# A decoder layer with quantized cross attention: turned probabilities copied as 32-bit words, and reordered steps in the value projection and the feed-forward

## The diff under test

The turned integers are copied out of PSUM as 32-bit words (two 16-bit integers each) instead of being converted, and read by TensorE as float16; the factor 2^24 goes into the scaling of the output. ScalarE copies quarters 0, 1 and 3, VectorE quarter 2. Steps of the value projection, of the first slots, of the key projection's prologue and of the exponential's table are reordered. In the feed-forward the square root comes before the scaling of the down weights, GpSimd's clips wait for the rounded inputs, the butterflies have three stages, the Hadamard matmuls have 256 columns and two steps of accumulation, and ScalarE scales one half of the second block to units. Cut to its core:

```diff
...
-        pT = at(o_pt, [32, P], BF16)
+
+
+        pT = at(o_pt, [32, P], F16)
+        pT_words = at(o_pt, [16 * P], I32)
 
         kT = at(o_kt, [H, STEPS, P], BF16)
-        vI = at(o_vi, [32, P], BF16)
+        vI = at(o_vi, [32, P], F16)
...
-            for stage in range(4):
+
+            for stage in range(3):
                 src, dst = tt[stage % 2], tt[(stage + 1) % 2]
-                a, b = (m[:, t, :].rearrange("p (n two m w) -> p n two m w", two=2, m=1 << stage, w=P)
+                a, b = (m[:, t, :].rearrange("p (n two m w) -> p n two m w", two=2, m=2 << stage, w=P)
                         for m in (src, dst))
                 if stage:
-                    eng.wait_ge(mark, 8 * t + 2 * stage)
+                    eng.wait_ge(mark, 6 * t + 2 * stage)
...
+        def pT_stored(u, q):
+
+            return (tdve, u + 1) if q == 2 else (tact, 3 * u + (1, 2, None, 3)[q])
+
+        def pT_quarter(q):
+            return pT_words[:, q * SCW // 2:(q + 1) * SCW // 2]
...
-                project_values(g, j, i, range(KC))
+                project_values(g, j, i, range(KC - 1))
                 if i == 1:
                     turn_scales()
+                project_values(g, j, i, range(KC - 1, KC))
...
-                for g, j, bank in steps[:2] if s == 0 else []:
+                for g, j, bank in steps[:1] if s == 0 else []:
                     project_values(g, j, bank, range(KC))
...
+                for g, j, bank in steps[1:2] if s == 0 else []:
+                    project_values(g, j, bank, range(KC))
...
-                if half == 0:
+                if half == 0 and group:
                     turn_values(group, 0)
                 if prev:
                     turn_p(s - 1, 0)
@@ -693,9 +714,11 @@
                 if late:
                     values(s - 2, 3)
                 if half == 0:
-                    turn_values(group, 1)
+                    turn_values(group, 1 if group else 0)
                 if prev:
                     turn_p(s - 1, 1)
+                if s == 1:
+                    turn_values(group, 1)
...
-            pe.wait_ge(xie, QT)
             for n in range(QT * 4):
                 t, c = n // 4, n % 4
+                if n == 0:
+                    pe.wait_ge(xie, 1)
+                elif n == 3:
+                    pe.wait_ge(xie, QT)
...
-                    last = pe.matmul(ps[:, 6 + n % 2, b * P:(b + 1) * P], uT[:, n % 2, b, :], had_sb,
-                                     start=True, stop=True)
+
+                    last = pe.matmul(ps[:, 6 + n % 2, b // 2 * N:(b // 2 + 1) * N], uT[:, n % 2, b, :],
+                                     had_sb[:, b % 2 * P:(b % 2 + 2) * P], start=(b % 2 == 0), stop=(b % 2 == 1))
...
-                dve.tensor_copy(pT[:, 8 * q:8 * q + 8, :].rearrange("p a b -> p (a b)"),
-                                ps[:, turn_bank["p", u, q], :].bitcast(I16)).then_inc(tdve, 1)
+                dve.tensor_copy(pT_quarter(q), ps[:, turn_bank["p", u, q], :].bitcast(I32)).then_inc(tdve, 1)
...
-                dve.tensor_scalar(o_all[:, t, h * HD:(h + 1) * HD], ps[:, 6, 0:HD], rinv[:, u:u + 1], None,
-                                  ALU.mult).then_inc(pvu, 1)
+                dve.tensor_scalar(o_all[:, t, h * HD:(h + 1) * HD], ps[:, 6, 0:HD], rinv[:, u:u + 1], F16_UNIT,
+                                  ALU.mult, ALU.mult).then_inc(pvu, 1)
...
-                if j == 1:
-                    round_queries()
                 key_evacuate(j - 1, 0)
                 key_max(j - 1, 0)
                 key_scale(j - 1, 0)
                 key_inverse(j - 1, 0)
                 key_units(j - 1, 0)
+                if j == 1:
+                    round_queries()
...
-                if half == 0:
-                    for g, j, _ in last[-2:]:
+                if half == 0 and s > 1:
+                    for g, j, _ in last:
                         max_values(g, j)
                     scale_values(group)
                 if now:
                     scale_scores(s, 1)
+                if s == 1:
+                    for g, j, _ in last[2:]:
+                        max_values(g, j)
+                    scale_values(group)
                 if late:
                     store_pT(s - 2, 2)
                 if half == 1:
                     store_values(group, 2)
                 if now:
                     scale_scores(s, 2)
-                if late:
-                    store_pT(s - 2, 3)
...
+            variance(x1, residual2)
             dve.wait_ge(wdm, 1)
             link(dve.tensor_reduce(wmean[:, 2:3], ps[:, 4, N:N + 4], AX, ALU.add))
             mean_of(2, wmean[:, 2:3])
             dve.sem_inc(wdsc, 1)
-            layernorm(x1, xn3, 2, residual2)
+            normalize(x1, xn3, 2)
...
+                cuts = (0, 2, 4) if t == 0 else (0, 2, 3, 4)
+                for n, (lo, hi) in enumerate(zip(cuts, cuts[1:])):
+                    dve.wait_ge(ye, 4 * t + hi)
+                    ins = dve.tensor_reduce(apart[:, t, n:n + 1], y_sb[:, t, lo * 512:hi * 512],
                                             AX, ALU.max, apply_absolute_value=True)
                 link(ins)
-                link(dve.tensor_reduce(amax[:, t:t + 1], ahalf[:, t, :], AX, ALU.max))
+                link(dve.tensor_reduce(amax[:, t:t + 1], apart[:, t, 0:len(cuts) - 1], AX, ALU.max))
                 scales_of(slice(t, t + 1))
-                link(to_units(y_sb[:, t, :], t))
+                dve.sem_inc(asc, 1)
                 for half in range(2):
                     part = slice(half * I // 2, (half + 1) * I // 2)
+                    if half and t:
+                        dve.wait_ge(yun, 1)
+                    else:
+                        link(dve.tensor_scalar(y_sb[:, t, part], y_sb[:, t, part], ascale[:, t:t + 1], MAGIC,
+                                               ALU.mult, ALU.add))
                     clip(ti[:, t, part], y_sb[:, t, part]).then_inc(tis, 1)
...
+            pool.wait_ge(wum, 1)
             for k in range(4):
                 pool.wait_ge(wdch, k + 1)
                 pool.tensor_scalar(wd32[k], wd32[k], MAGIC + 1.0, MAGIC - 1.0, ALU.min, ALU.max).then_inc(wdclip, 1)
...
-                act.activation(pT[:, 8 * q:8 * q + 8, :].rearrange("p a b -> p (a b)"),
-                               ps[:, turn_bank["p", u, q], :].bitcast(I16), ACT.Copy).then_inc(tact, 1)
+                act.activation(pT_quarter(q), ps[:, turn_bank["p", u, q], :].bitcast(I32), ACT.Copy).then_inc(tact, 1)
...
+            bound(2)
             store_projected_queries()
-            bound(2)
...
+            act.activation(exp_table[:, :], id32[:, 0:1], ACT.Exp)
+            store_scales()
...
                 if s == 0:
-                    for g, j, bank in steps:
+                    for g, j, bank in steps[:2]:
                         store_projected_values(g, j, bank)
                 if prev:
                     exponentials(s - 1)
+                if s == 1:
+                    for g, j, bank in value_steps(0)[2:]:
+                        store_projected_values(g, j, bank)
+                if 0 <= s - 2 < UNITS:
+                    store_pT(s - 2, 3)
...
-            scale_down(0)
-            scale_down(1)
             std(2)
-            scale_down(2)
-            scale_down(3)
+            for k in range(3):
+                scale_down(k)
             act.activation(junk[:, 0:1], ones[:, 0:1], ACT.Silu).then_inc(achain, 1)
             act.wait_ge(achain, 1)
             for t in range(QT):
                 act.wait_ge(xit, t + 1)
                 act.activation(xiT[:, :, t * P:(t + 1) * P],
-                               ps[:, 4 + t, :].bitcast(BF16)[:, 0:D].rearrange("p (k a) -> p k a", k=KC),
+                               ps[:, 4 + 3 * t, :].bitcast(BF16)[:, 0:D].rearrange("p (k a) -> p k a", k=KC),
                                ACT.Copy).then_inc(xie, 1)
+            scale_down(3)
...
+                if t:
+                    act.wait_ge(asc, t + 1)
+                    act.activation(y_sb[:, t, I // 2:], y_sb[:, t, I // 2:], ACT.Identity, scale=ascale[:, t:t + 1],
+                                   bias=magic[:, 0:1]).then_inc(yun, 1)
...
-    return dict(ident=eye, rotate=rotate, cosT=np.ascontiguousarray(cos), sinT=np.ascontiguousarray(sin), had=had)
+    return dict(ident=eye, rotate=rotate, cosT=np.ascontiguousarray(cos), sinT=np.ascontiguousarray(sin),
+                had=np.concatenate([had, had, -had], 1))
...
```

More of the change, by code:

```diff
@@ L12 @@
 I16 = mybir.dt.int16
+I32 = mybir.dt.int32
 ALU = mybir.AluOpType
@@ L36 @@
 LN255 = math.log(255.0)
+F16_UNIT = 2.0 ** 24
 RING = 5
@@ L151, in build @@
         rinv = small([UNITS])
+        exp_table = small([1])
         ps = es.enter_context(nc.psum_tensor("ps", [P, 8, 512], F32))
@@ L223, in build @@
         ones = at(rest + 10752, [P])
-        had_sb = at(rest + 11264, [P])
+        had_sb = at(rest + 8192, [3 * P])
         xi = at(rest + 11776, [QT, D], BF16)
@@ L250, in build @@
```

(44 more changed lines are left out.)

## The program it belongs to

```python
# 1 cross attention: 16 heads of 32, 4096 context tokens
q = fq_sym((ln(x) @ Wq + bq) / sqrt(32), axis=-1)      # 127 steps a head and row
k = fq_sym(cond @ Wk + bk, axis=-1)
v = fq_sym(cond @ Wv + bv, axis=tokens)
attn = fq_unsigned(softmax(q @ k.T), axis=-1)          # round(x / (max/255)), 0..255
x = x + (attn @ v) @ Wp + bp
# 2 latent attention: 16 heads of 128 (+64 with rope), 256 tokens
x = x + softmax((q2 @ k2.T) / sqrt(128)) @ v2 @ W_O
# 3 feed-forward, weights ternary, activations 8 bit
h = silu(bitlinear(ln(x), w_gate)) * bitlinear(ln(x), w_up)      # 2048 wide
x = x + bitlinear(fwht(h), w_down)                     # Walsh-Hadamard of length 2048, / sqrt(2048)
```

## Where the time went without the edit

| | us |
|---|---|
| time, median of 3 (637.55 to 642.52) | 640.27 |
| profiled execution: time / span | 637.43 / 635.6 |
| busy: TensorE, VectorE, ScalarE, GpSimd | 546.7, 483.3, 372.1, 36.9 |
| 200 to 250 (cross attention): TensorE, VectorE, ScalarE busy | 44.95, 47.29, 43.15 |
| exponentials: first and last start | 146.7, 379.9 |
| VectorE copy of a turned quarter (128x1024 int16 to bf16) | 0.69 |
| 240.25 to 247.35: idle gaps of VectorE; wait of TensorE for the exponential's end | 0.17; 0.48 |
| four fp32 Hadamard matmuls of 128 columns | 0.89 |
| two scalings of a quarter of the down weights by ScalarE, before the square root | 4.08 |
| granted TensorE clock: 330 to 400; 600 to 636 | about 0.67; 0.85 |

### Profiler output for the unedited kernel

One profiled execution on the slowest core, in us unless ns is written; L12 is line 12 of the kernel. 1 busy time (PEld: TensorE's weight loads), 2 busy tenths in 40 slices (PEclk: granted clock), 3 DMA queues, 4 the chain that ended last, 5 costly groups with the idle time before them and its releaser, 6 DMA issues. The chain is left out here.

```text
span 635.6 us, 10683 instructions
## 1 busy us (share of the span) xinstructions
PE 546.7 (86%) x4318; PEld 346.4 (55%) x4318; DVE 483.3 (76%) x880; ACT 372.1 (59%) x392; POOL 36.9 (6%) x30
## 2 busy tenths in 40 slices
PE   2899999997999899889977886799997999934787
PEld 1344555544556555555555664488884656611374
DVE  2599999957999899989997993202663895977795
ACT  5525564448889799979878784101126474562343
POOL 0200000002000200110020000000000000036000
PEclk9999999999999999999997665899999999985979
DMA  9523200053434434424542797000606605100000
GB/s 326 208 68 121 78 1 1 1 182 134 134 133 135 133 134 138 162 102 160 163 164 78 275 402 296 0 1 1 264 1 264 265 0 200 67 0 1 0 1 33
DMA packets 18896, 76.67 MB, mean 121 GB/s; under 512 B 1952, under 2 KB 3104, under 8 KB 16800
## 3 DMA queue, kind: packets, MB, share of 16 engines
q1 hardware_dynamic: 18848, 76.00, 33.1%
HBM read 75.20 MB, written 0.79 MB: 120 GB/s over the span
## 5 line engine op out<-in xcount | busy, mean ns | idle before, releaser
L1036 DVE CUSTOM_DVE_ANT_0 arena<-ps,arena 128x1024 f32<-128x1024 f32 x128 | 153.9, 1219 | 16.0 <-issue 9.4
L1398 ACT ACTIVATE arena<-arena,small 128x4096 int16<-128x4096 f32 x32 | 121.8, 3805 | 0.0
L599 PE MATMUL ps<-small,arena 128*128 128x128 bf16 x1024 | 88.3, 236 | 22.8 <-ACT arena L1398 14.8
L558 PE MATMUL ps<-arena 128*128 128x512 f16 x384 | 99.9, 380 | 0.0
L524 PE MATMUL ps<-arena 128*128 128x512 f16 x384 | 85.2, 379 | 1.0 <-DVE arena L967 0.9
L599 PEld LDWEIGHTS ps<-small,arena 128*128 128x128 bf16 x1024 | 65.6, 105 | 35.8 <-ACT arena L1398 17.2
L1405 ACT ACTIVATE arena<-ps 128x1024 bf16<-128x1024 int16 x64 | 65.5, 1024 | 31.1 <-PE ps L599 30.8
L731 PE MATMUL ps<-arena 128*128 128x256 f32 (+1 forms) x288 | 68.7, 398 | 0.7 <-ACT arena L1468 0.7
L731 PEld LDWEIGHTS ps<-arena 128*128 128x128 f32 x288 | 55.8, 194 | 11.8 <-issue 3.3
L524 PEld LDWEIGHTS ps<-arena 128*128 128x128 f16 x384 | 37.1, 98 | 43.3 <-issue 1.3
L615 PEld LDWEIGHTS ps<-arena 128*128 128x128 bf16 x1024 | 43.5, 99 | 29.4 <-issue 5.0
(11 more groups left out here) (153 smaller groups left out, 750.6 us busy)
## 6 DMA issues: line engine op xcount, KB each, us to landing
arena<-key_scales SPq DMA_DIRECT2D x64, 512.0 KB, 4.7
arena<-in_ctxT SPq DMA_DIRECT2D x8, 1024.0 KB, 5.5
arena<-in_wg SPq DMA_DIRECT2D x1, 4096.0 KB, 12.0
arena<-in_wo SPq DMA_DIRECT2D x1, 4096.0 KB, 12.0
arena<-in_wu SPq DMA_DIRECT2D x1, 4096.0 KB, 22.0
arena<-in_wd SPq DMA_DIRECT2D x4, 1024.0 KB, 6.0
arena<-in_wuq SPq DMA_DIRECT2D x1, 3072.0 KB, 24.4
arena<-in_wkr SPq DMA_DIRECT2D x1, 2048.0 KB, 12.4
```

What stands on the lines that cost most here:

```text
L558: last = pe.matmul(ps[:, bank, :], wv16[wpart][:, k, g * P:(g + 1) * P], ctx16[cpart][:, k, tok], start=(k == 0 and i == 0), stop=(k == KC ...
L599: last = pe.transpose(ps[:, bank, :].bitcast(BF16)[:, b * P:(b + 1) * P], p16[u % 2][:, (8 * q + b) * P:(8 * q + b + 1) * P].bitcast(BF16) ...
L1036: dve.tensor_tensor_reduce(sc[:, u % 2, i * SCW:(i + 1) * SCW], ps[:, 2 * (n % 2):2 * (n % 2) + 2, :].rearrange("p a b -> p (a b)"), skb[: ...
L1398: act.activation(p16[u % 2], sc[:, u % 2, :], ACT.Exp, bias=ebias[:, u % 2:u % 2 + 1], scale=sq[:, i:i + 1], accum_out=rsum[:, u:u + 1]).t ...
```

## A guess before measuring

The prediction took ScalarE to set cross attention's pace before the change and TensorE after it. Its terms, 14 + 2.5 + 0.5 + 7 = 24 us off 640, gave 616 us, 607 to 625 in 8 of 10 cases.

## Measured

Faster: a run takes 4.7% less time than it did.

The kernel after takes 609.76 us (median of 4, 608.22 to 610.85) against 639.39 us for the kernel before on the same chip (median of 4, the three runs of 640.27 and one more): ratio 0.953, 95% interval 0.948 to 0.958. Its profiled execution has a span of 608.8 us, 26.8 less than before; the medians differ by 29.6.

A forecast was written before the change was run, and what follows sets the result against it.

The forecast's parts named there:

- ScalarE sets the pace: Cross attention: before the change ScalarE limits the unit at 7.10 us, VectorE and TensorE just behind; after, ScalarE alone needs about 6.45.
- a 512-word copy costs 0.60 us instead of 1.02: Cross attention, ScalarE: each copy of turned integers shortens thus; the added third copy falls into the gap behind the exponential.
- The forecast's case for a slower kernel: 32-bit copies as dear as before lengthen ScalarE's loop 0.3 us; doubled fp32 products cost 7 us: 657 us; over 1% slower, 0.01.
- TensorE becomes the limit: Cross attention: TensorE's work stays, 7.10 less its gap of 0.48 is 6.6; 6.7 us expected in units with value projections.
- this term, forecast at 14 us (9.6 and 4): Cross attention: shorter units save 9.6 us over 24 units with value projections and 4 over the last eight, about 14.
- The first exponential started earlier: Cross attention: starting the first exponential before the last two value stores gives 2 to 3 us.
- the key projection at most 1: Key projection: TensorE is already full there, so the change gives at most 1 us.
- The feed-forward starts its gate matmuls 7 us earlier: Feed-forward: rounded input comes about 9 us forward; three scalings and a table load before ScalarE's turned copy leave 7.
- The dropped butterfly stage and the doubled Hadamard matmuls cancel: Feed-forward: dropped stage saves 2.3 us per half; Hadamard products go from 0.85 to 1.7 us on eight blocks; net 0.

## Review

### Why the prediction was right, and where its terms were off

**The outcome and its cause.** The forecast was 616 us, in a range of 607 to 625; the kernel went from 639.39 to 609.76 us. The main cause is in cross attention: copying the turned integers as 32-bit words and giving ScalarE three of a unit's four quarters to copy. Those two edits alone on the kernel before took it from 639.78 to 622.05 us, with the steady unit (one head and 128 query rows) at 6.46 us instead of 7.10. Neither is enough by itself. In the kernel after, converting copies put back in the new division made the unit 7.16 us (ScalarE without a gap) and the kernel 631.98; word copies in the old division made the unit 6.83 and 7.03 us in turn, with the exponential waiting for VectorE, and the kernel 624.48.

**ScalarE sets the pace, and a 512-word copy costs 0.60 us instead of 1.02.** Right: 592 ns, and the third copy fits in the gap in which ScalarE waited for the first quarter turned, 0.71 us before and 0.28 after. The forecast's case for a slower kernel, three copies as dear as before, would not have cost 0.3 us a unit: three converting copies made it 7.16 instead of 7.10.

**TensorE becomes the limit.** Right as a mechanism: it is busy 38.70 of 38.70 us in steady units. The size was off: the forecast subtracted its shown wait, 0.48 us, got 6.6 and said 6.7; it is 6.46. The profile models the end of a matmul group, and the next group overlaps it, so the gap that it shows was too short. From the start of the last products to the start of the next unit's turning it was 0.84 us before and is 0.21 when packed; 7.10 - 0.63 = 6.47. Over the units this term, forecast at 14 us (9.6 and 4), came to 16.8 between the third and the last exponential: 13.2 in the units with value projections, and 3.6 in the seven intervals of the last eight units, where most went from 7.0 to between 5.9 and 6.6. The granted clock there was 0.68 before and 0.83 after. Before the change the clock did not set the pace, as the intervals stayed at 7.0 while it moved between 0.50 and 0.78; with the change it did in part: in the kernels with both edits the seven intervals together took 47.7 us at 0.86 and 49.5 at 0.77, against 52.7 before.

**The first exponential started earlier gives 2 to 3 us; the key projection at most 1.** Wrong way round. The first exponential starts 6.2 us earlier (146.66 to 140.48), but the second only 2.9 and the third 2.5. Nearly all that remains was there before the units began. TensorE ahead of its first key projection and in it, kernel before, then kernel after:

```profile
26.45 0.49 PE L485 MATMUL ps<-small 128*128 128x128 f32 x2 [3.00 <-ACT arena L1363]
26.78 10.52 PE L524 MATMUL ps<-arena 128*128 128x512 f16 x48
```

```profile
24.43 10.52 PE L542 MATMUL ps<-arena 128*128 128x512 f16 x48
```

It starts at 24.43 instead of 26.78 us, because ScalarE now makes its pass over the next block of the context, which bounds its values, before it stores the projected queries. TensorE was full inside the key projection, but had waited 3.0 us just ahead of it; the forecast read only the inside. The early exponential itself brought 0.4 us at most, as TensorE had the same work to do before it could turn the next quarters. The traces show this; no run took it apart. That the two terms together came out near their forecast, 2.5 us for 3, is luck.

**The feed-forward starts its gate matmuls 7 us earlier.** Right, 7.9: they start 12.5 us after the mean of the down weights instead of 20.4. The forecast named two reorderings for it, holding GpSimd back until VectorE has rounded the inputs, and taking the square root ahead of the weight scalings, and did not say what either does alone. With GpSimd's wait removed and the early square root kept the start was 14.9 us after the mean, with the wait kept and the square root in its old place 12.9, with neither 20.4. Each alone brings most of it. With both, what ends last is ScalarE's scalings and table loads, as forecast: its copy of the turned inputs follows them without a wait. With only one of them VectorE's rounding ends last, and ScalarE waits 1.7 to 2.1 us for the turned inputs behind it.

**The dropped butterfly stage and the doubled Hadamard matmuls cancel.** Right: with four butterfly stages and 128-column matmuls put back the kernel took 610.54 us, against 609.76. A stage saves 2.4 us for the first half; the blocks of the last half come every 2.16 us instead of 1.33. What was not foreseen is 1.3 us at the first butterfly, held up by GpSimd.

In sum: the forecast took 24 us off; the medians differ by 29.6 and the profiled spans by 26.8. Of these 26.8, 2.5 are at the start, 16.8 between the third and the last exponential, 2.0 from there to the second block, and 6.7 in the feed-forward, and 1.3 were given back in the second block. Of the 2.0, 1.3 come from the end of the last unit and 0.7 from 16 matmuls that took 7.82 us instead of 8.58, at a granted clock of 0.84 in this stretch instead of 0.75. The 1.3 given back are at the start of the second block: its first 176 matmuls took 41.1 us instead of 39.9, at a granted clock below 1.00 in both. They are no cost of the change, as the kernel after with only the square root put back took 154.9 us for this block, and the kernel before 155.1; what made this block longer in single executions stays open.

### What to carry to other kernels

When three engines are within a tenth of each other, take work off the first and the second at once, and find the next floor from starts in a packed place of the trace, not from the gaps that it shows. Small integers in 16 bits can be copied in pairs as 32-bit words, as here with pairs below 2^24, if the reader can take the bits as they are (here as float16, with 2^24 put back in a scaling that is done anyway); ask on which engine this is shorter, as here it was only on ScalarE. Two reorderings that lead to the same point are not added: ask what each leaves as the limit when the other is in place.

### What was not expected of the hardware

Some VectorE operations waited here for the end of the GpSimd operation in progress. Two float32 tensor_scalar steps of 128x512 took 4.04 us beside GpSimd and 0.88 without; one of 128x2 took 1.40 us and ended with GpSimd's clip; a tensor_tensor of 128x1024 with both inputs in SBUF took up to 2.90 instead of 1.23. GpSimd lost too: its last four clips took 9.42 us where three butterflies met them, and 7.48 where one did. In the same stretch a scalar_tensor_tensor that reads PSUM kept its time, 0.75. The Trainium skill, page "SBUF — State Buffer", section "SBUF: two separate sides", says that VectorE (in a two-port mode, or with two SBUF inputs against a GpSimd operation that reads SBUF) and GpSimd take one shared pair of ports for a whole instruction, and the other blocks fully; these numbers agree.

VectorE's copy of a turned quarter from PSUM did not get shorter with half the elements: 686 ns for 128x1024 int16 to bfloat16, 686 ns for 128x512 int32. The page "VectorE: DVE Perf Modes" of the Trainium skill, in its section on the TRN2 errata, says that bf16 data taken as INT32 halve VectorE's time. For this copy, out of PSUM and with int16 converted to bfloat16 before, the measurement says otherwise; only ScalarE gained, 1.02 to 0.59 us. The same page states under "Specifications" that integers pass through float32 and are exact only below 2^24, and the largest pair here is 255 x 65536 + 255 = 16,711,935, just under 16,777,216; no run here tried a larger one.

The product of 128x32 with weights read as float16 (integers 0 to 255 as bit patterns, all below float16's normal range) took what it took with bfloat16, 178 and 179 ns.
